# Two cross-attention layers: contexts loaded behind the due stack of keys, maxima twenty ahead, rows signalled by half, Wo loaded first

## The chip, the cores and the metric

One NeuronCore of a Trainium2 chip runs the whole program. The metric is the device time of one execution in microseconds (us). The engines are named as the profile names them: PE (TensorE: matrix products), DVE (VectorE), ACT (ScalarE), POOL (GpSimd) and SP (SyncE, which here only issues DMAs). Each engine executes its own instructions in order and waits for the others by semaphores.

## What is computed

Two cross-attention layers over the same context of 1601 positions, in float32. Four batches, 256 queries, width 512, 32 heads of 16.

```python
# layer 0: low-rank additions to each weight, 8 key heads shared by 32 query heads
q = x @ (Wq + 2 Aq Bq);  k = ctx @ (Wk + 2 Ak Bk);  v = ctx @ (Wv + 2 Av Bv)
att = softmax(q k^T / 4) v                       # per head
x = x + att @ (Wo + 2 Ao Bo)
# layer 1: 32 key heads, biases, a mask over the context, and a layer norm
q = x Wq^T + bq;  k = ctx Wk^T + bk;  v = ctx Wv^T + bv
att = softmax(where(mask, q k^T / 4, -inf)) v
y = x + att Wo^T + bo
x = (y - mean(y)) / sqrt(var(y) + 1e-5) * ln_g + ln_b
```

## The kernel before

**Units.** A unit is four heads of one batch: 32 units in layer 0, then 32 in layer 1, eight for each batch. A unit has three kinds of inner work on PE. Its 32 *maxima* (`max`, line 909) multiply 128 queries by 402 keys into one of three ring banks, and DVE reduces each to one number a query. Its 26 *scores* (lines 929 and 934: 13 tiles of up to 124 keys, two halves) are exponentiated by ACT into `p_sb`. Its 13 *values* (line 952) multiply those by the value heads. The two halves of a score or a maximum use rows 0 to 63 and 64 to 127 of the array, two heads each.

**Rows of maxima.** The maximum is subtracted inside the product. When all 32 maxima of a unit are reduced, DVE collects them, PE turns them into rows (`turn m`, line 916), DVE casts the rows, and SP copies them by four small DMAs into `q_stack`, as two extra rows of each half (line 1398). The first score of the unit waits for all four (`s_m[u % 3]`).

**Stacks of keys.** `k_stack` holds three stacks; a stack serves two units in layer 0 and one in layer 1. Keys are projected from the context on PE (`k`, line 840), split by ACT and POOL, written to `k_dram` (line 1361) and loaded as a stack by six DMAs of 200 KB into 16 partitions each (line 1383), and in layer 1 two more for the mask's rows (line 1389). The stack of unit u + 2 is issued at the entry of unit u, behind a wait for the last scores of the stack three before it. Scores and maxima wait for all of a stack.

**Contexts.** `ctx_sb` holds one context in four pieces (three of 992 KB, one of 226 KB). When the last product that reads a piece has been issued, its successor's load is put into SP's order at once (`done`, line 171, to `load_ctx`, line 1297). There are seven changes of context: three within layer 0, the fourth into layer 1, and three within layer 1.

**The order.** `Plan` writes one list of steps, from which every engine takes its own. It keeps a rough clock of PE, DVE and ACT. The next maximum goes first if the count of maxima lags behind a lead: 32 for each unit entered or begun, plus `LEAD`. A maximum of a unit may be placed once its stack has been put into the list; the list knows nothing of how long a stack takes to land. Background products (`k`, `v`, `q`, `o`) go between by due times. All DMAs stand in one queue, SP's.

**The beginning.** Layer 0's weights are folded with their low-rank factors on PE and DVE (`fold`, line 823) in the order k, q, v, o. Factors share two places of `att_t` and `att` (`lora_slot`), so those of Wo follow the fold of Wq. Wo itself is loaded from the list, behind the first stack.

Of the kernel before, what the change touches and what calls it, by code (L numbers as in the profile page):

```python
# [22 lines left out]
class Plan:  # L23
# [4 lines left out]
    def __init__(self, B, UB, QT, KT, NT, CT, NC, NM, CHUNKS, LEAD, RING, chunks_of_keys):  # L28
# [25 lines left out]
        self.todo, self.writes = [], []  # L54
# [39 lines left out]
    def read(self):  # L94
        name, self.unread = self.unread, None
        kind = name[0]
# [182 lines left out]
    def turn(self, entry):  # L279
# [37 lines left out]
    def prologue(self):  # L317
# [7 lines left out]
        self.step("load w", "wo")  # L325
        self.step("load lora", "o")
# [50 lines left out]
    def ready(self, entry):  # L377
# [88 lines left out]
    def load_stack(self):  # L466

        self.step("stack", self.next_stack)
        self.stacked, self.next_stack = self.next_stack, None

    def score(self, s, half):
        u, i = divmod(s, self.NT)
        n = 2 * s + half
        self.enter("half", half, self.score_free[n % 2])
# [6 lines left out]
        self.write_keys(s)  # L481

# [29 lines left out]
    def main(self):  # L512
        NT, CHUNKS = self.NT, self.CHUNKS
        total, s, half, places = self.UNITS * NT, 0, 0, 6
        while self.values_done < total:
# [10 lines left out]
            score_wait = max(0.0, self.score_free[(2 * s + half) % 2] - self.begins("half", half)) if score else None  # L526
# [60 lines left out]
    NORM = {"sums": 950, "variance": 200, "root": 0, "centre": 620, "inverse": 200, "normalise": 620}  # L587
# [8 lines left out]
def cross_attention_pair(nc, x, xT, ctxT, mask, w0, w1, out):  # L596
# [32 lines left out]
    LEAD = 12  # L629
# [41 lines left out]
    with ctx:  # L671
# [40 lines left out]
        lora_a = att_t[0:RANK, :, :].rearrange("p k s -> p (k s)")  # L712
        lora_b = att[0:RANK, :, :].rearrange("p q h -> p (q h)")
# [28 lines left out]
        s_w = {n: sem(f"s_w_{n}") for n in ("a0", "b0", "a1", "b1", "wq", "wk0", "wv0", "wo", "wk1", "wv1", "wq1", "wo1",  # L742
# [6 lines left out]
        s_m = [sem(f"s_m{i}") for i in range(3)]  # L749
# [14 lines left out]
        lora_slot = {"k": 0, "q": 1, "v": 0, "o": 1}  # L764
# [36 lines left out]
        def lora_loaded(e, n):  # L801
            s = lora_slot[n]
            e.wait_ge(s_w[f"a{s}"], 16 if n in "kq" else 32)
            e.wait_ge(s_w[f"b{s}"], 16 if n in "kq" else 32)
# [10 lines left out]
        def tensor(engine):  # L815
            e = Once(engine)
            for kind, *a in steps:
                if kind == "fold":
# [5 lines left out]
                                  lora_a[:, s * H + k * P:s * H + (k + 1) * P], lora_b[:, s * H:s * H + w],  # L824
# [94 lines left out]
                elif kind == "score":  # L919
# [6 lines left out]
                    e.wait_ge(s_m[u % 3], 64 * (u // 3 + 1))  # L926
# [149 lines left out]
        def vector(engine):  # L1076
# [8 lines left out]
            for kind, *a in steps:  # L1085
# [32 lines left out]
                elif kind == "read turn q":  # L1118
# [4 lines left out]
                    if u >= 3:  # L1123
                        e.wait_ge(s_m[u % 3], 64 * (u // 3))
# [21 lines left out]
                elif kind == "read turn m":  # L1146
                    u, = a
                    e.wait_ge(s_made["turn m"], u + 1)
                    if u >= 2:
                        e.wait_ge(s_m[(u - 2) % 3], 64 * ((u - 2) // 3 + 1))  # L1150
# [136 lines left out]
        def sync(engine):  # L1287
            e = Once(engine)

            def load_lora(n):  # L1290
                s = lora_slot[n]
                if n in "vo":
                    e.wait_ge(s_made["fold"], fold_count["k" if n == "v" else "q"])
                engine.dma_start(lora_a[:, s * H:(s + 1) * H], w0[f"A{n}T"]).then_inc(s_w[f"a{s}"], 16)
                engine.dma_start(lora_b[:, s * H:s * H + widths[n]], w0[f"B{n}"]).then_inc(s_w[f"b{s}"], 16)
# [9 lines left out]
            def load_xt(b):  # L1305
                if b >= 2:
# [11 lines left out]
            engine.dma_start(wv0[:, :, :], by_tile(w0["Wv"])).then_inc(s_w["wv0"], 16)  # L1318
            e.wait_ge(s_x_rows, X_ROWS)
# [14 lines left out]
            for kind, *a in steps:  # L1334
                if kind == "load lora":
                    load_lora(a[0])
                elif kind == "load w":
                    engine.dma_start(wo[:, :, :], by_tile(w0["Wo"])).then_inc(s_w["wo"], 16)
# [53 lines left out]
                elif kind == "read turn m":  # L1392
                    u, = a
                    e.wait_ge(s_taken["turn m"], u + 1)
                    for half in range(2):
                        for part in range(2):
                            at, of = 64 * half + XROW + 1 + part, ROWS // 2 * (2 * half + part)
                            engine.dma_start(raw(q_stack[at:at + 1, u % 3, :, :]).rearrange("o j (q n) -> o (j q) n", n=P),
                                             raw(m_turned[of:of + ROWS // 2, u % 2, :])).then_inc(s_m[u % 3], 16)
# [48 lines left out]
```

## Time and profile before

| | us |
|---|---|
| median of three runs | 1794.33 |
| lowest and highest | 1787.55 and 1794.78 |
| the profiled execution | 1788.64 |
| its span, first to last instruction | 1786.9 |
| PE busy | 1696.2 (95%) |
| DVE busy | 1256.7 (70%) |
| ACT busy | 1022.5 (57%) |

The profile is one execution. Its views are the page, the waits by releaser, the chain of work that ended last, the order in time of one engine, and windows, which give busy time, count of instructions, granted clock and DMA share for chosen stretches. Ends of PE's instructions are modelled, so PE's idle time is best read from starts.

### The profile page before, as it was taken

Reading aid. Unit: us, or ns where it says so; the run is one execution under the profiler, and the core shown is the slowest. Engines: PE = TensorE matmul, PEld = TensorE weight load, DVE = VectorE, ACT = ScalarE, POOL = GpSimd, SP = SyncE. Lnnn points to the kernel's source line nnn. Section 1 sums busy time; section 2 is a strip of 40 time slices with the busy share of each in tenths; the row PEclk is TensorE's granted clock in tenths of the full one; section 3 lists DMA queues with packets and bytes.
Section 4 is the critical chain, followed back from the end, with each engine's and each line's share of the span. In section 5 each row is a group of like instructions: output and inputs, shape, how many; then the busy total and the mean of one; then the engine's idle time right before and its main releaser. Section 6 shows DMA issues by size and latency. Waiting matters only on the chain.

```text
span 1786.9 us, 43754 instructions
## 1 busy us (share of the span) xinstructions
PE 1696.2 (95%) x18340; PEld 1193.5 (67%) x18340; DVE 1256.7 (70%) x2743; ACT 1022.5 (57%) x1896; POOL 176.3 (10%) x260
## 2 busy tenths in 40 slices
PE   6799999999999999999999999998999989999996
PEld 4566666676656766665667777776777677777663
DVE  2667776777758788776765776776777767777661
ACT  0056665666656666665655655665666656666554
POOL 2010121102120001121201100000000000000000
PEclk9799999999999999999999999999999999999997
DMA  8832335212353222224433444442554245344310
GB/s 203 234 81 48 66 84 151 48 32 72 84 151 66 30 48 62 63 84 125 101 42 77 85 80 106 58 58 42 104 86 57 38 64 118 44 59 58 46 25 13
DMA packets 65029, 138.12 MB, mean 77 GB/s; under 512 B 12540, under 2 KB 49436, under 8 KB 64832
## 3 DMA queue, kind: packets, MB, share of 16 engines
q1 hardware_dynamic: 64832, 135.33, 37.6%
q8 instruction: 144, 2.36, 0.6%
q14 instruction: 53, 0.43, 0.1%
HBM read 97.84 MB, written 34.89 MB: 74 GB/s over the span
## 4 chain that ended last, share of the span: by engine, by line
PE 86%; DMA 5%; DVE 3%; ACT 2%; SPq 2%; issue 1%; POOL 0%; DVEq 0%; ACTq 0%; POOLq 0%
PE value L952 21%; PE ring L909 13%; PE work L840 12%; PE work L860 11%; PE score L934 8%; PE score L929 8%; PE work L885 3%; PE work L990 3%; DMA k_stack<-k_dram 2%; PE ring L897 2%; PE work L868 1%; DVE chunk_max L1130 1%; ACT p_sb L1028 1%; DMA ctx_sb<-ctxT 1%; PE ring L962 1%
## 5 line engine op out<-in xcount | busy, mean ns | idle before, releaser
L1028 ACT ACTIVATE p_sb<-score 124x512 f32<-124x512 f32 (+1 forms) x1664 | 931.8, 598 | 639.8 <-PE score L934 317.7
L1130 DVE TENSOR_REDUCE chunk_max<-ring 128x1 f32<-128x402 f32 x2048 | 1055.8, 569 | 202.3 <-PE ring L909 187.8
L909 PE MATMUL ring<-k_stack,q_stack 64*128 64x402 f32 x2048 | 780.6, 454 | 16.3 <-DMA k_stack<-k_dram 10.5
L952 PE MATMUL value<-p_sb,v_sb 124*32 124x256 f32 x6656 | 422.5, 389 | 0.2 <-ACT p_sb L1028 0.2
L909 PEld LDWEIGHTS ring<-k_stack,q_stack 64*128 64x128 f32 x2048 | 356.9, 188 | 86.4 <-DVE chunk_max L1130 32.3
L934 PE MATMUL score<-q_stack,k_stack 64*124 64x256 f32 (+1 forms) x1664 | 362.3, 324 | 23.8 <-DMA q_stack<-few_rows 15.4
L929 PE MATMUL score<-q_stack,k_stack 64*124 64x512 f32 (+1 forms) x832 | 381.3, 503 | 1.9 <-ACT p_sb L1028 1.5
L860 PE MATMUL work<-wv,ctx_sb 64*124 64x128 f32 x3840 | 371.3, 278 | 3.1 <-issue 1.6
L860 PEld LDWEIGHTS work<-wv,ctx_sb 64*124 64x124 f32 x3840 | 341.2, 185 | 13.3 <-PE work L860 7.1
L840 PE MATMUL work<-ctx_sb,wk 64*128 64x402 f32 x1280 | 309.2, 518 | 6.2 <-DMA ctx_sb<-ctxT 4.9
L952 PEld LDWEIGHTS value<-p_sb,v_sb 124*32 124x32 f32 x6656 | 190.9, 111 | 160.7 <-issue 54.0
L934 PEld LDWEIGHTS score<-q_stack,k_stack 64*124 64x124 f32 (+1 forms) x1664 | 238.9, 184 | 79.6 <-ACT p_sb L1028 32.6
L929 PEld LDWEIGHTS score<-q_stack,k_stack 64*124 64x124 f32 (+1 forms) x832 | 144.3, 183 | 78.7 <-ACT p_sb L1028 42.7
L840 PEld LDWEIGHTS work<-ctx_sb,wk 64*128 64x128 f32 x1280 | 150.4, 189 | 31.0 <-issue 9.4
L1256 POOL CAST k_parts<-full 128x402 fp32r<-128x402 f32 x80 | 41.6, 520 | 634.8 <-ACT full L1039 623.3
L1267 POOL CAST q_nat<-full 128x512 fp32r<-128x512 f32 x32 | 19.7, 617 | 824.5 <-DVE full L1115 666.5
L885 PE MATMUL work<-wq,xt_sb 64*128 64x128 f32 x1024 | 94.3, 290 | 5.3 <-ACT v_sb L1050 2.1
L885 PEld LDWEIGHTS work<-wq,xt_sb 64*128 64x128 f32 x1024 | 81.7, 193 | 16.1 <-PE work L885 6.8
L1125 DVE CAST q_stack<-ring 128x512 fp32r<-128x512 f32 x64 | 44.0, 689 | 50.8 <-PE ring L897 48.5
L990 PE MATMUL work<-wo,att_t 64*128 64x512 f32 x256 | 77.8, 624 | 0.8 <-ACT att_t L1060 0.6
L1258 POOL TENSOR_TENSOR k_parts<-full,k_parts 128x402 fp32r<-128x402 f32 x80 | 77.3, 966 | 6.4
L1050 ACT ACTIVATE v_sb<-work 124x512 f32<-124x512 f32 (+2 forms) x100 | 38.4, 455 | 58.1 <-PE work L860 48.8
(66 smaller groups left out, 553.4 us busy)
## 6 DMA issues: line engine op xcount, KB each, us to landing
k_stack<-k_dram SPq DMA_DIRECT2D x288, 200.1 KB
k_dram<-k_parts SPq DMA_DIRECT2D x60, 402.0 KB, 2.7
ctx_sb<-ctxT SPq DMA_DIRECT2D x24, 992.0 KB, 6.9
k_dram<-k_parts SPq DMA_DIRECT2D x20, 395.0 KB, 3.3
q_stack<-few_rows SPq DMA_DIRECT2D x256, 2.0 KB
wq<-l_Wq SPq DMA_DIRECT2D x2, 1024.0 KB, 12.7
xt_sb<-xT SPq DMA_DIRECT2D x4, 512.0 KB, 13.0
wo<-l_Wo SPq DMA_DIRECT2D x2, 1024.0 KB, 9.0
```

The source lines that it names most:

```text
L840: done = engine.matmul(work[:, n, 0:MW], w[rows, k, col * P:(col + 1) * P], ctx_sb[rows, k, lo:lo + MW], start=(p == 0), stop=(p == 2 * KT ...
L860: done = engine.matmul(work[0:TT, n, j * P:(j + 1) * P], ctx_sb[rows, k, t0:t0 + TT], w[rows, k, col * P:(col + 1) * P], start=(p == 0), s ...
L885: done = engine.matmul(work[:, n, 0:P], xt_sb[rows, z % 2, k, n * P:(n + 1) * P], wq[rows, k, col * P:(col + 1) * P], start=(p == 0), stop ...
L909: engine.matmul(ring[bank_of["max", u, half, m]][:, 0:MW], q_stack[rows, u % 3, j, q * P:(q + 1) * P], k_stack[rows, 2 * (z % 3) + (u % 2 ...
L929: engine.matmul(score_bank[n % 2][0:tn, :], k_stack[rows, slot + u % 2, t0:t0 + tn], q_stack[rows, u % 3, :, :].rearrange("p j q -> p (j q)"),
L934: done = engine.matmul(score_bank[n % 2][0:tn, j * S:(j + 1) * S], k_stack[rows, slot + j, t0:t0 + tn], q_stack[rows, u % 3, j, :], start= ...
L952: done = engine.matmul(value_bank[32 * j:32 * j + 32, 0:S], v_sb[0:tn, seq % 2, i, head * VW:head * VW + 32], p_sb[0:tn, (2 * n + j % 2) % ...
L990: done = engine.matmul(work[:, n, :], att_t[rows, k, n * P:(n + 1) * P], wo[rows, k, :], start=(p == 0), stop=(p == 2 * KT - 1))
L1028: engine.activation(p_sb[0:tn, n % PLACES, :], score_bank[n % 2][0:tn, :], ACT.Exp, scale=SCALE).then_inc(s_exp, 1)
L1125: engine.tensor_copy(q_stack[:, u % 3, :, :].rearrange("d j q -> d (j q)"), ring[bank_of["turn q", u]][:, :]).then_inc(s_taken["turn q"], 1)
L1130: engine.tensor_reduce(chunk_max[:, u % 2, half, m // NM, m % NM:m % NM + 1], ring[bank_of["max", u, half, m]][:, 0:MW], AX.X, ALU.max)\
L1258: engine.tensor_tensor(dst[:, 1, :], one, dst[:, 0, :], ALU.subtract).then_inc(s_part, 1)
```

## The change

Five edits in one.

- *Contexts.* `done` no longer puts a load into the list but into `ctx_loads`. `load_stack` empties that behind the stack it has just put into the list; `score` empties it too whenever no stack is due. A product may read a piece four tiles of scores after its load was put into the list, not two.
- *Lead.* `LEAD` is 20, not 12. The plan's clock now also counts a score as ready only 4.5 us after its unit's maxima are turned (`rows_at`).
- *Rows.* `s_m` has a semaphore for each half; a score waits for the two copies of its own half.
- *Root.* In the layer norm the square root on ACT follows the two centring steps, and two empty steps (`time`) stand between it and the inverse on DVE.
- *Wo first.* The factors of Wo have a place of their own, in the second half of `xt_sb`, and they and Wo are loaded in the fixed part of SP's program, ahead of the constant rows of `k_stack`. The load of the second x waits for the fold of Wo.

```diff
@@ done: what follows the last reader of a piece of context @@
-                    self.ctx_now[c], self.ctx_since[c] = z + 1, self.now
-                    self.step("load ctx", z + 1, c)
+                    self.ctx_now[c], self.ctx_since[c] = z + 1, None
+                    self.ctx_loads.append((z + 1, c))
@@ ready @@
-            return all(self.ctx_now[c] == z and (z == 0 or self.ctx_since[c] + 2 <= self.now) for c in chunks)
+            return all(self.ctx_now[c] == z and (z == 0 or self.ctx_since[c] is not None and self.ctx_since[c] + 4 <= self.now) for c in chunks)
@@ load_stack @@
         self.stacked, self.next_stack = self.next_stack, None
+        self.load_ctx()
+
+    def load_ctx(self):
+        for z, c in self.ctx_loads:
+            self.step("load ctx", z, c)
+            self.ctx_since[c] = self.now
+        self.ctx_loads = []
@@ score @@
-        self.enter("half", half, self.score_free[n % 2])
+        self.enter("half", half, max(self.score_free[n % 2], self.rows_at[u]))
...
         self.write_keys(s)
+        if self.next_stack is None:
+            self.load_ctx()
@@ turn @@
+        if kind == "turn m":
+            self.rows_at[name[1]] = max(self.vector_free, end + self.HOP) + 4500
@@ read: the layer norm's steps @@
-                self.slow += [("variance", b), ("root", b)]
-                self.slow += [("centre", b, r) for r in range(self.QT)] + [("inverse", b)]
+                self.slow += [("variance", b)] + [("centre", b, r) for r in range(self.QT)]
+                self.slow += [("root", b), ("time",), ("time",), ("inverse", b)]
@@ prologue @@
-        self.step("load w", "wo")
-        self.step("load lora", "o")
@@ cross_attention_pair @@
-    LEAD = 12
+    LEAD = 20
...
+        lora_a.append(xt_sb[0:RANK, 1, 0:2, :].rearrange("p k s -> p (k s)"))
+        lora_b.append(xt_sb[0:RANK, 1, 2:4, :].rearrange("p k s -> p (k s)"))
...
-        lora_slot = {"k": 0, "q": 1, "v": 0, "o": 1}
+        lora_slot = {"k": 0, "q": 1, "v": 0, "o": 2}
@@ tensor: score @@
-                    e.wait_ge(s_m[u % 3], 64 * (u // 3 + 1))
+                    e.wait_ge(s_m[u % 3][half], 32 * (u // 3 + 1))
@@ sync: load_xt, and the fixed part @@
             def load_xt(b):
+                if b == 1:
+                    e.wait_ge(s_made["fold"], fold_count["o"])
...
             engine.dma_start(wv0[:, :, :], by_tile(w0["Wv"])).then_inc(s_w["wv0"], 16)
+            load_lora("o")
+            engine.dma_start(wo[:, :, :], by_tile(w0["Wo"])).then_inc(s_w["wo"], 16)
             e.wait_ge(s_x_rows, X_ROWS)
```

Three places show what this does to the order of instructions. In the rows of the order, line numbers of the changed kernel are some 14 to 18 higher.

PE at the first score of unit 52 in layer 1. The rows with 113 keys are the last scores of unit 51, line 885 is a query projection, line 916 the turn of maxima. Before:

```order
L868 MATMUL work<-wv,ctx_sb 113x128
L934 MATMUL score<-q_stack,k_stack 113x256 x2
L909 MATMUL ring<-k_stack,q_stack 128x402
L868 MATMUL work<-wv,ctx_sb 113x128 x3
L934 MATMUL score<-q_stack,k_stack 113x256 x2
L885 MATMUL work<-wq,xt_sb 128x128 x16
L916 MATMUL ring<-ident,m_nat 16x128
L909 MATMUL ring<-k_stack,q_stack 128x402
L934 MATMUL score<-q_stack,k_stack 124x256 x2
L909 MATMUL ring<-k_stack,q_stack 128x402
L934 MATMUL score<-q_stack,k_stack 124x256 x2
L952 MATMUL value<-p_sb,v_sb 32x256 x20
```


The changed kernel, around the same turn of unit 52 (line 930 there; 923 is a maximum, 874 a value projection, 948 a score, 966 a value):

```order
L923 MATMUL ring<-k_stack,q_stack 128x402
L948 MATMUL score<-q_stack,k_stack 124x256 x2
L923 MATMUL ring<-k_stack,q_stack 128x402
L966 MATMUL value<-p_sb,v_sb 32x256 x16
L930 MATMUL ring<-ident,m_nat 16x128
L948 MATMUL score<-q_stack,k_stack 124x256 x2
L923 MATMUL ring<-k_stack,q_stack 128x402
L948 MATMUL score<-q_stack,k_stack 124x256 x2
L923 MATMUL ring<-k_stack,q_stack 128x402
L874 MATMUL work<-wv,ctx_sb 124x128 x8
L948 MATMUL score<-q_stack,k_stack 124x256 x2
L923 MATMUL ring<-k_stack,q_stack 128x402
```


Before, the turn stands one maximum ahead of unit 52's first score. In the changed kernel it stands among the scores of unit 51; the last of these, the tile of 113 keys, follows 39 rows behind it.

SP at the second change of context, in layer 0. `ctx_sb` is a piece of a context, `k_stack<-k_dram` a stack, `q_stack` the rows of maxima. Before:

```order
L1302 DMA ctx_sb<-ctxT 128x4x496
L1361 DMA k_dram<-k_parts 128x2x402 x2
L1398 DMA q_stack<-few_rows 1x4x128 x4
L1302 DMA ctx_sb<-ctxT 128x4x496 x2
L1302 DMA ctx_sb<-ctxT 128x4x113
L1361 DMA k_dram<-k_parts 128x2x402
L1361 DMA k_dram<-k_parts 128x2x395
L1383 DMA k_stack<-k_dram 16x2x1601 x6
L1308 DMA xt_sb<-xT 128x4x256
```


The changed kernel:

```order
L1318 DMA ctx_sb<-ctxT 128x4x496
L1379 DMA k_dram<-k_parts 128x2x402 x2
L1416 DMA q_stack<-few_rows 1x4x128 x4
L1318 DMA ctx_sb<-ctxT 128x4x496 x2
L1318 DMA ctx_sb<-ctxT 128x4x113
L1379 DMA k_dram<-k_parts 128x2x402
L1379 DMA k_dram<-k_parts 128x2x395
L1401 DMA k_stack<-k_dram 16x2x1601 x6
L1326 DMA xt_sb<-xT 128x4x256
```


The sequence of copies is the same; three pieces of the context stand ahead of the stack in both. The third and the fourth change read alike, apart from the place of one group of row copies.

SP at the sixth change of context, in layer 1 (1389 and 1407: the mask's rows). Before:

```order
L1383 DMA k_stack<-k_dram 16x2x1601 x6
L1389 DMA k_stack<-few_rows 1x2x1601 x2
L1398 DMA q_stack<-few_rows 1x4x128 x4
L1383 DMA k_stack<-k_dram 16x2x1601 x6
L1389 DMA k_stack<-few_rows 1x2x1601 x2
L1302 DMA ctx_sb<-ctxT 128x4x496 x2
L1398 DMA q_stack<-few_rows 1x4x128 x4
L1302 DMA ctx_sb<-ctxT 128x4x496
L1302 DMA ctx_sb<-ctxT 128x4x113
L1383 DMA k_stack<-k_dram 16x2x1601 x6
L1389 DMA k_stack<-few_rows 1x2x1601 x2
```


The changed kernel:

```order
L1401 DMA k_stack<-k_dram 16x2x1601 x6
L1407 DMA k_stack<-few_rows 1x2x1601 x2
L1416 DMA q_stack<-few_rows 1x4x128 x4
L1318 DMA ctx_sb<-ctxT 128x4x496 x2
L1401 DMA k_stack<-k_dram 16x2x1601 x6
L1407 DMA k_stack<-few_rows 1x2x1601 x2
L1416 DMA q_stack<-few_rows 1x4x128 x4
L1318 DMA ctx_sb<-ctxT 128x4x496
L1318 DMA ctx_sb<-ctxT 128x4x113
L1401 DMA k_stack<-k_dram 16x2x1601 x6
L1407 DMA k_stack<-few_rows 1x2x1601 x2
```


Before, two pieces stood behind a stack and two between stacks, behind row copies. In the changed kernel the first two stand directly ahead of the same stack. At the seventh change the changed kernel has two pieces, row copies and the two other pieces ahead of one stack.

On PE, 13 to 16 maxima stand between the entry of a unit of layer 1 and the first maximum on the stack issued there, where it was 17 to 23; mean 13.3 and 20.0.

## Rows read from the trace of the kernel before

**Rows 1.** The page: busy engines, and the granted clock in 40 slices.

```profile
PE 1696.2 (95%) x18340; PEld 1193.5 (67%) x18340; DVE 1256.7 (70%) x2743; ACT 1022.5 (57%) x1896; POOL 176.3 (10%) x260
...
PEclk9799999999999999999999999999999999999997
```

**Rows 2.** Waits by releaser: us in total, times, longest us.

```profile
PE score L934 <- DMA q_stack<-few_rows: 15.4, 7, 3.9
PE ring L909 <- DMA k_stack<-k_dram: 10.5, 3, 3.8
PE work L823 <- DMA att<-l_Bo: 10.3, 1, 10.3
PE score L934 <- ACT p_sb L1028: 7.3, 5, 2.5
ACT rstd L1074 <- DVE rstd L1202: 6.2, 1, 6.2
PE work L840 <- DMA ctx_sb<-ctxT: 4.9, 3, 2.7
```

**Rows 3.** The chain around the first score of unit 52: start us, us, what.

```profile
1459.23 1.60 DMA q_stack<-few_rows
1460.97 0.54 PE score L934
```

**Rows 4.** Waits of SP's queue, line of the stack's loads; columns of rows 2.

```profile
SPq L1383 <- PE score L934: 54.9, 23, 5.1
```

**Rows 5.** Windows, line L909: 31 stretches from stack issue to first maximum, summed.

```profile
sum 486.48, PE 211.35 PEld 98.91; mean PE 6.82 PEld 3.19
```

**Rows 6.** SP in order of time, unit 50's stack: start us, us, what.

```profile
1350.88 2.64 SPq L1383 DMA_DIRECT2D k_stack<-k_dram  x6
```

**Rows 7.** Windows behind it: length, busy (x count), clock, DMA share, GB/s.

```profile
1350.90:1361.90 11.00, 10.73 (x149) 8.16 (x146) 8.88 (x21) 6.97 (x13) 1.58 (x3) 1.00 0.86 116
1361.90:1362.90 1.00, 0.87 (x13) 0.67 (x11) 1.00 (x3) 0.73 (x2) 0.00 (x0) 1.00 0.02 8
```

**Rows 8.** The chain at the stack of unit 35, issued behind key writes.

```profile
950.50 0.37 SPq L1383
...
954.00 9.64 DMA k_stack<-few_rows
```

**Rows 9.** Windows, line L909: the 12 us behind a stack issue, two of 31.

```profile
1218.91:1230.91 12.00, 4.14 (x8) 1.88 (x8) 0.72 0.74 106
...
1613.97:1625.97 12.00, 6.31 (x18) 2.92 (x18) 1.00 0.79 106
```

**Rows 10.** SP's issues in order of time at the second change of context.

```profile
289.51 1.54 SPq L1302 DMA_DIRECT2D ctx_sb<-ctxT  x3
...
293.26 4.75 SPq L1383 DMA_DIRECT2D k_stack<-k_dram  x6
```

**Rows 11.** The chain there: the last copy of the stack of unit 10.

```profile
297.54 12.95 DMA k_stack<-k_dram
```

**Rows 12.** SP's issues in order of time at the first change of context.

```profile
75.80 0.93 SPq L1302 DMA_DIRECT2D ctx_sb<-ctxT  x2
...
84.90 2.77 SPq L1383 DMA_DIRECT2D k_stack<-k_dram  x6
```

**Rows 13.** The chain there: the last load of a context.

```profile
88.18 12.86 DMA ctx_sb<-ctxT
```

**Rows 14.** PE in order of time: fold of Wo, later first key product.

```profile
55.42 7.16 PE L823 MATMUL work<-att,att_t 16*128 16x512 f32 x8 [10.32 <-DMA att<-l_Bo]
...
88.47 0.57 PE L840 MATMUL work<-ctx_sb,wk 64*128 64x402 f32 x1
```

**Rows 15.** SP's issues in order of time: the first stack.

```profile
39.97 2.67 SPq L1383 DMA_DIRECT2D k_stack<-k_dram  x6
```

**Rows 16.** Windows: eight stretches at half clock, one and the sum.

```profile
1459.94:1466.77 6.83, 5.79 (x47) 2.90 (x48) 0.75 (x2) 1.08 (x2) 0.00 (x0) 0.50 0.93 129
...
sum 44.38, PE 38.67 PEld 23.39 DVE 17.05 ACT 17.47 POOL 1.91; mean PE 4.83 PEld 2.92 DVE 2.13 ACT 2.18 POOL 0.24
```

More of the change, by code:

```diff
@@ L53, in __init__ @@
         self.ctx_now, self.ctx_since, self.chunk_product = [0] * NC, [0] * NC, [None] * NC
-        self.todo, self.writes = [], []
+        self.rows_at = {}
+        self.todo, self.writes, self.ctx_loads = [], [], []
         self.stacked, self.next_stack = 1, None
@@ L525, in main @@
             score = s < total and s - self.values_done < places and turned
-            score_wait = max(0.0, self.score_free[(2 * s + half) % 2] - self.begins("half", half)) if score else None
+            score_wait = max(0.0, max(self.score_free[(2 * s + half) % 2], self.rows_at[u]) -
+                             self.begins("half", half)) if score else None
             lag = CHUNKS * (1 + (s + half / 2) / NT) + self.LEAD - sum(self.max_at)
@@ L585, in main @@
         assert not self.todo and self.current is None
-    NORM = {"sums": 950, "variance": 200, "root": 0, "centre": 620, "inverse": 200, "normalise": 620}
+    NORM = {"sums": 950, "variance": 200, "root": 0, "time": 0, "centre": 620, "inverse": 200, "normalise": 620}
     def norm(self):
@@ L711, in cross_attention_pair @@
         rstd = sb("rstd", [P, QT])
-        lora_a = att_t[0:RANK, :, :].rearrange("p k s -> p (k s)")
-        lora_b = att[0:RANK, :, :].rearrange("p q h -> p (q h)")
+        lora_a = [att_t[0:RANK, 2 * i:2 * i + 2, :].rearrange("p k s -> p (k s)") for i in range(2)]
+        lora_b = [att[0:RANK, i, :] for i in range(2)]
+        lora_a.append(xt_sb[0:RANK, 1, 0:2, :].rearrange("p k s -> p (k s)"))
+        lora_b.append(xt_sb[0:RANK, 1, 2:4, :].rearrange("p k s -> p (k s)"))
         mask_rows = p_sb[0:B, 0:4, :].rearrange("p a n -> p (a n)")[:, 0:T].bitcast(I32)
@@ L740, in cross_attention_pair @@
         s_x_rows = sem("s_x_rows")
-        s_w = {n: sem(f"s_w_{n}") for n in ("a0", "b0", "a1", "b1", "wq", "wk0", "wv0", "wo", "wk1", "wv1", "wq1", "wo1",
+        s_w = {n: sem(f"s_w_{n}") for n in ("a0", "b0", "a1", "b1", "a2", "b2", "wq", "wk0", "wv0", "wo", "wk1", "wv1", "wq1", "wo1",
                                             "rows", "cols", "mask", "x")}
@@ L748, in cross_attention_pair @@
         s_kx = [sem(f"s_kx{i}") for i in range(3)]
-        s_m = [sem(f"s_m{i}") for i in range(3)]
+        s_m = [[sem(f"s_m{i}{half}") for half in range(2)] for i in range(3)]
         s_out = sem("s_out")
@@ L802, in lora_loaded @@
             s = lora_slot[n]
-            e.wait_ge(s_w[f"a{s}"], 16 if n in "kq" else 32)
-            e.wait_ge(s_w[f"b{s}"], 16 if n in "kq" else 32)
+            e.wait_ge(s_w[f"a{s}"], 32 if n == "v" else 16)
+            e.wait_ge(s_w[f"b{s}"], 32 if n == "v" else 16)
             e.wait_ge(s_w[{"k": "wk0", "q": "wq", "v": "wv0", "o": "wo"}[n]], 16)
@@ L1123, in vector @@
                     if u >= 3:
-                        e.wait_ge(s_m[u % 3], 64 * (u // 3))
+                        for half in range(2):
+                            e.wait_ge(s_m[u % 3][half], 32 * (u // 3))
                     engine.tensor_copy(q_stack[:, u % 3, :, :].rearrange("d j q -> d (j q)"),
@@ L1149, in vector @@
                     if u >= 2:
-                        e.wait_ge(s_m[(u - 2) % 3], 64 * ((u - 2) // 3 + 1))
+                        for half in range(2):
+                            e.wait_ge(s_m[(u - 2) % 3][half], 32 * ((u - 2) // 3 + 1))
                     engine.tensor_copy(m_turned[:, u % 2, :], ring[bank_of["turn m", u]][0:2 * ROWS, 0:P])\
@@ L1291, in load_lora @@
                 s = lora_slot[n]
[L1292 to L1295, printed above, removed]
+                if n == "v":
+                    e.wait_ge(s_made["fold"], fold_count["k"])
+                engine.dma_start(lora_a[s], w0[f"A{n}T"]).then_inc(s_w[f"a{s}"], 16)
+                engine.dma_start(lora_b[s][:, 0:widths[n]], w0[f"B{n}"]).then_inc(s_w[f"b{s}"], 16)
             def load_ctx(z, c):
@@ L1336, in sync @@
                     load_lora(a[0])
-                elif kind == "load w":
-                    engine.dma_start(wo[:, :, :], by_tile(w0["Wo"])).then_inc(s_w["wo"], 16)
                 elif kind == "load layer 1":
@@ L1398, in sync @@
                             engine.dma_start(raw(q_stack[at:at + 1, u % 3, :, :]).rearrange("o j (q n) -> o (j q) n", n=P),
-                                             raw(m_turned[of:of + ROWS // 2, u % 2, :])).then_inc(s_m[u % 3], 16)
+                                             raw(m_turned[of:of + ROWS // 2, u % 2, :])).then_inc(s_m[u % 3][half], 16)
                 elif kind == "normalise":
```

2 lines of the change are left out of this document (1 added, 1 removed).

## Prediction

> **What bounds the kernel now.** The page comes first: PE is busy for 95% of a span of 1786.9 us, and its clock row shows 9 (2.4 GHz) in nearly every slice [rows 1]. So a gain or a loss must be a hole in PE's stream, or the half clock (1.2 GHz) behind one. The waits, sorted by releaser, name PE's long holes [rows 2]: scores of layer 1 for their rows of maxima (15.4 us in 7 waits; 7.3 us in 5 more stand under ACT), maxima for a stack of keys (10.5 us in 3), the fold of Wo for its factors (10.3 us), key products for a context (4.9 us). The chain then shows what a hole is made of.
>
> Unit 52 is the pattern of the first kind [rows 3]: the last of its four row copies is issued at 1459.23 and lands 1.60 us later, and the score starts at 1460.97. The order says why: the maxima of unit 52 are turned one maximum ahead of its first score.
>
> The profiled execution took 1788.64 us, 5.7 below the median of the runs (1794.33). The sum is made against it and carried over at the end. 0.5% (9 us) is about what a measurement of this kernel tells from no change.
>
> **Twenty maxima ahead.** LEAD goes from 12 to 20. By the order the maxima of a unit are now turned about half a unit ahead of its first score, so the row waits go: 15.4 us at least, 22.7 with those under ACT [rows 2]. With a microsecond for turns that now share a visit of PE I take **-24**, from -15 to -28. The half clock behind these holes comes below.
>
> The price is at the other end. A unit's first maximum needs its whole stack. In layer 1 a stack may be issued when the scores of three stacks back are done, which is at the entry of the unit two before; SP waits there (54.9 us in 23 waits [rows 4]). None of this moves. But by the order 20 maxima stand on PE between that entry and the first maximum on the new stack (17 to 23 over 31 units), and 13 now in nearly every unit: the 32 of the next unit, less the 20 made ahead, and one. Scores there go from 16 to 11 and pieces of value projections from 16 to 10, so the stretch shrinks as a whole.
>
> Three numbers decide. (a) From a stack's issue to its first maximum PE takes 486.48 / 31 = 15.7 us now [rows 5]; 13/20 of it is 10.2. (b) From issue to landing: a stack issued at 1350.88 [rows 6] keeps the DMA engines 86% busy for 11.0 us, and then 2% [rows 7]; one issued from 950.50, behind two key writes, landed at 954.00 + 9.64 = 963.64, after 13.1 us [rows 8]. I take 12. (c) By a second road: in the 12 us after issue PE begins 8 to 18 maxima [rows 9], 14.8 on the mean of 31 windows; so it has 13 behind it after 13/14.8 x 12 = 10.5 us. PE, which came 3.7 us late on the mean, now comes 1.5 to 1.8 us early, and it works in order: it waits with everything queued behind that maximum (scores, and so ACT; maxima, and so DVE). 31 units x 1.8 = 56 us. Two units issue their stack late today, behind key writes as in rows 8: some 4 us more each. At the last two changes of context two pieces come directly ahead of a stack: some 5 us each. That makes 74; ACT and DVE catch up while PE stands and are less in the way later, for which I take off 12. **+62**, from +25 (most of it hidden) to +85.
>
> **Contexts behind the stack.** Loads are held back only while a stack is due and not yet issued; else they go out at the next score. With maxima further ahead a stack seldom has to be held, so the list is mostly emptied at once. The order shows it: at the second, third and fourth change of context three loads still stand ahead of the stack. At the second the trace has the loads at 289.51 and the stack at 293.26 [rows 10], with its last copy landing at 297.54 + 12.95 = 310.49 and PE waiting for it [rows 11]. SP now reaches the loads earlier, since it no longer waits for the turn of maxima first, but PE comes earlier too. Of 10.5 us 6 to 7 should stay: **-4**, from -10 to +4.
>
> The first change of context does what its words say. Two loads at 75.80 go behind the stack of 84.90 [rows 12]. Today the last two loads (992 and 226 KB) follow that stack, which lands about 11.5 us after issue, at 96.4; they land at 88.18 + 12.86 = 101.04 [rows 13], 4.6 us later. Two of 992 KB need 1.63 times that and land at 103.9. The first key product, which starts at 88.47 today [rows 14], gets five more scores and some ten maxima ahead of it (about 5 us): a wait of 10.4 in place of 2.7. **+8**, from +2 to +11. That key products start four tiles after their load (not two) is within these 5 us.
>
> **Wo first.** PE folds Wo from 55.42, after 10.32 us of waiting, for 7.16 us [rows 14]. With Wo there early the fold follows the mask's turn at 45 and ends at 52. Next comes the first stack: issued at 39.97 today [rows 15], landed 12 later, and now behind 1.09 MB more; at the pace of 1.2 MB in 4.6 us that is 4 us. Maxima start at about 56, not at 62.6: **-7**, from -5 to -8. The load of the second x waits on SP for the fold, with no copy due behind it at that time.
>
> **Rows of each half.** A score of the first half stops waiting for two of four copies. With rows half a unit ahead nobody waits for them: 0. Two waits for one stand on DVE ahead of casts whose copies landed long before: 0.
>
> **Root later.** ACT waited 6.2 us once for the variance [rows 2]; two turns later it doesn't, and DVE gets two turns before it needs the root. Neither bounds the kernel: 0, from -3 to 0. Behind the last unit the same steps stand in the same order.
>
> **Clock.** Behind eight waits for rows and stacks stands a stretch at a granted clock of 0.50, 44.38 us in all, like the 6.83 us behind unit 52 [rows 16]. Half of it is lost: 22 us, 14 behind rows (which go), 8 behind stacks at the second to fourth change of context (which mostly stay). Of the new waits about ten should pass 3 us, as those eight did in the main, with 2 us lost behind each. **+6**, from -12 to +15.
>
> **Sum.** 62 - 24 - 4 + 8 - 7 + 6 = +41; 1788.6 + 41 = 1829.6. The runs' median lies 5.7 above the profiled run, within a scatter of 7.2; I add half: **1832**, 2.1% slower.
>
> **A rule that speaks for the change.** A stack's 1.2 MB move at 116 GB/s in the window of [rows 7]. The Trainium skill (page "DMA: Bandwidth & Descriptors", section "Anatomy of one DMA") fits one DMA with 2.0 us plus its bytes over 436 GB/s. By that fit, an estimate, a stack would be in place some 5 us after issue, no maximum would wait, and rival one would be the result. The rows of this case contradict it for these copies into 16 partitions, so it adds nothing to that rival's chance.
>
> **Rivals.** *One: the stacks are in time (faster).* If a stack lands within 10 us of issue, or PE takes over 12 us for the 13 maxima, the 62 and the 20 of clock vanish: 1788.6 - 24 - 4 + 8 - 7 - 14 = 1748; with a third of the waits left 1768; and up to 6 more on the runs' scale. For it: in four of the 31 windows PE begins only 8 to 12 maxima in 12 us. Against it: these four lie behind row waits or at half clock, both of which go; the others have 15.5, and the 13th comes at 10.1 us. It decides where the mean wait of a unit is under 0.5 us. *Two: they cancel (no change).* With 1 us a unit, more of it regained, and no more half clock than today, stacks cost 30: 1788.6 + 30 - 24 - 4 + 8 - 7 = 1792. *Three: the contexts really get behind the stacks,* which the order denies: 7 less, 1825. *Four: a late stack makes the next rows late too,* above 1868.
>
> **How the numbers follow.** Slower by stack waits 0.65, with a range of its own from 1804 to 1868 (its terms' ends, not all at once). Rival one 0.20, at 1748 to 1783. Rival two 0.12. Beyond 1868 0.03. The range takes in rival two and the slow part of rival one: 1776 to 1868. Faster by over 0.5% (below 1785) 0.20, within it 0.12, slower 0.68.
>
> **What will show it.** Right: PE's waits name stack transfers ahead of maxima with 40 us or more, in some 20 units of layer 1; row waits near 0; no wait for Wo's factors; one of 6 to 11 us for the first key product's context; stack waits still at the second to fourth change of context. Wrong: stack waits of layer 1 under 25 us, or as long, with other waits of PE shrunk by as much.

## The result and the profile after

The changed kernel takes **1834.05 us** (median of 4 runs, 1829.86 to 1838.64) against 1794.55 for the kernel before on the same chip: a ratio of 1.0226, 95% interval 1.0188 to 1.0265. It is slower by 1.9% to 2.7%. The forecast was 1832, slower. The profiled execution has a span of 1828.1 us, 41.2 more than before.

The page of the changed kernel: span, busy engines, granted clock in 40 slices, and the chain by engine:

```profile
span 1828.1 us, 43842 instructions
PE 1699.5 (93%) x18340; PEld 1200.1 (66%) x18340; DVE 1255.8 (69%) x2743; ACT 1020.4 (56%) x1896; POOL 175.8 (10%) x260
...
PEclk8799999999999999999999999989899999899999
...
PE 78%; DMA 11%; SPq 5%; DVE 2%; ACT 2%; issue 1%; POOL 0%; DVEq 0%; ACTq 0%; POOLq 0%
```

PE is busy for 1699.5 us where it was 1696.2 [rows 1]: no work was added, PE stands. The waits of the changed kernel say for what (us in total, times, longest us), and of SP's queue the line of the stack's loads:

```profile
PE ring L923 <- DMA k_stack<-few_rows: 56.7, 16, 9.1
PE ring L923 <- DMA k_stack<-k_dram: 11.8, 3, 5.4
PE work L854 <- DMA ctx_sb<-ctxT: 11.4, 2, 9.4
PE score L948 <- ACT p_sb L1042: 10.3, 10, 2.7
...
SPq L1401 <- PE score L948: 206.4, 24, 13.3
```

Beside [rows 2]: the scores' wait for rows and the fold's for Wo are gone. In their place maxima wait 56.7 us for stacks of layer 1 (their last two copies come from few_rows, those of layer 0 from k_dram), and the first key product 9.4 us for a context. SP stood 54.9 us in all at the stack's scores [rows 4]; now it stands 206.4, so it is ready before the scores of three stacks back are done. The point of issue has not moved; PE comes too early. One such unit, first in SP's order of issues and then in the chain (start us, us, what):

```profile
1575.49 2.64 SPq L1401 DMA_DIRECT2D k_stack<-k_dram  x6
```

```profile
1578.18 0.62 SPq L1407
1578.84 8.08 DMA k_stack<-few_rows
1586.92 0.14 issue
1587.05 0.59 PE ring L923
```

Issued at 1575.49, landed at 1586.92, 11.4 us later, and the maximum starts at once. Over the 31 stacks of layer 1 the last copy lands 12.1 us after the first issue on the mean, as before.

### The profile page after: what moved, and what is told of

Read it like the earlier page. It is cut to its first block, busy times and chain, and to the rows that moved or that the text cites. A ratio compares the mean times of both kernels' runs of the same rounds, so it can differ in the third digit from the quotient of the medians.

```text
span 1828.1 us, 43842 instructions
## 1 busy us (share of the span) xinstructions
PE 1699.5 (93%) x18340; PEld 1200.1 (66%) x18340; DVE 1255.8 (69%) x2743; ACT 1020.4 (56%) x1896; POOL 175.8 (10%) x260
## 4 chain that ended last, share of the span: by engine, by line
PE 78%; DMA 11%; SPq 5%; DVE 2%; ACT 2%; issue 1%; POOL 0%; DVEq 0%; ACTq 0%; POOLq 0%
PE value L966 20%; PE ring L923 12%; PE work L854 11%; PE work L874 10%; DMA k_stack<-few_rows 8%; PE score L943 7%; PE score L948 7%; PE work L899 3%; SPq L1401 3%; PE work L1004 3%; DMA k_stack<-k_dram 2%; PE work L882 2%; DVE chunk_max L1145 1%; PE ring L911 1%; PE ring L976 1%
## 5 line engine op out<-in xcount | busy, mean ns | idle before, releaser
L923 PE MATMUL ring<-k_stack,q_stack 64*128 64x402 f32 x2048 | 777.1, 457 | 73.9 <-DMA k_stack<-few_rows 56.7
L923 PEld LDWEIGHTS ring<-k_stack,q_stack 64*128 64x128 f32 x2048 | 350.3, 187 | 158.4 <-issue 94.7
L966 PE MATMUL value<-p_sb,v_sb 124*32 124x256 f32 x6656 | 429.4, 393 | 0.4 <-ACT p_sb L1042 0.4
L874 PE MATMUL work<-wv,ctx_sb 64*124 64x128 f32 x3840 | 376.6, 279 | 0.9
L943 PE MATMUL score<-q_stack,k_stack 64*124 64x512 f32 (+1 forms) x832 | 371.5, 499 | 1.8 <-ACT p_sb L1042 0.8
L948 PE MATMUL score<-q_stack,k_stack 64*124 64x256 f32 (+1 forms) x1664 | 355.0, 318 | 10.4 <-ACT p_sb L1042 10.3
L854 PE MATMUL work<-ctx_sb,wk 64*128 64x402 f32 x1280 | 303.3, 515 | 12.6 <-DMA ctx_sb<-ctxT 11.4
L899 PE MATMUL work<-wq,xt_sb 64*128 64x128 f32 x1024 | 90.5, 291 | 6.5 <-DVE full L1131 2.4
L1064 ACT ACTIVATE v_sb<-work 124x512 f32<-124x512 f32 (+2 forms) x100 | 38.3, 453 | 54.1 <-PE work L874 44.3
## 6 DMA issues: line engine op xcount, KB each, us to landing
wq<-l_Wq SPq DMA_DIRECT2D x2, 1024.0 KB, 11.2
```

What stands on the lines that cost most here:

```text
L854: done = engine.matmul(work[:, n, 0:MW], w[rows, k, col * P:(col + 1) * P], ctx_sb[rows, k, lo:lo + MW], start=(p == 0), stop=(p == 2 * KT ...
L874: done = engine.matmul(work[0:TT, n, j * P:(j + 1) * P], ctx_sb[rows, k, t0:t0 + TT], w[rows, k, col * P:(col + 1) * P], start=(p == 0), s ...
L899: done = engine.matmul(work[:, n, 0:P], xt_sb[rows, z % 2, k, n * P:(n + 1) * P], wq[rows, k, col * P:(col + 1) * P], start=(p == 0), stop ...
L923: engine.matmul(ring[bank_of["max", u, half, m]][:, 0:MW], q_stack[rows, u % 3, j, q * P:(q + 1) * P], k_stack[rows, 2 * (z % 3) + (u % 2 ...
L943: engine.matmul(score_bank[n % 2][0:tn, :], k_stack[rows, slot + u % 2, t0:t0 + tn], q_stack[rows, u % 3, :, :].rearrange("p j q -> p (j q)"),
L948: done = engine.matmul(score_bank[n % 2][0:tn, j * S:(j + 1) * S], k_stack[rows, slot + j, t0:t0 + tn], q_stack[rows, u % 3, j, :], start= ...
```

## Experiments

Two theories stood at the start. **S**: LEAD 20 leaves too few maxima between a stack's issue and its first use, so PE waits for the stack. **R**: the rest of the change costs it. A third, **L**: running so far ahead costs by itself, and the stack is only where PE happens to stand. All ratios are to the kernel before, which ran beside each; its medians were 1789.6, 1791.1 and 1790.4 us here, and 1794.6 beside the changed kernel. So a difference between kernels that did not run beside each other is taken from their ratios or from the spans of the profiled executions; 1% is 18 us.

### LEAD alone, both ways

```diff
-    LEAD = 20
+    LEAD = 12
```

> The changed kernel with LEAD back at 12 and all else of the change kept. Theory S (the stack's landing): LEAD 20 leaves 13 maxima between the issue of a layer-1 stack and the first maximum on it, which PE passes before the copies land; with 12 about 20 maxima stand there again (19 to 24 by the order), so the 56.7 us of waits for layer-1 stacks and most of the 12 us of extra half clock go, and some row waits come back (rows are turned 3 to 11 maxima ahead of their first score): 1775 to 1795 us, layer-1 stack waits under 8 us. Theory R (the rest of the change costs it: loads of contexts, Wo, rows of halves, other interleaving): 1820 to 1840 us, since all of that is still there.

Measured: **1764.19 us**, ratio 0.9867 (0.9834 to 0.9900). Its longest waits of PE; no line for a stack of layer 1 or for rows is left among them:

```profile
PE work L854 <- DMA ctx_sb<-ctxT: 11.9, 2, 9.5
PE ring L923 <- DMA k_stack<-k_dram: 9.4, 3, 4.5
PE score L948 <- ACT p_sb L1042: 8.9, 8, 2.7
```

The other way round, LEAD 20 in the kernel before:

> The kernel before with LEAD at 20 alone. Theory S: the waits for layer-1 stacks appear here too (45 to 65 us), row waits go (15 to 22 us), some ten stretches of half clock are added: 1820 to 1845 us. Theory R: only the row waits go and the rest stays, 1765 to 1795 us.

Measured: **1843.33 us**, ratio 1.0314 (1.0280 to 1.0348), and in its waits:

```profile
PE ring L909 <- DMA k_stack<-few_rows: 50.0, 19, 7.0
PE ring L909 <- DMA k_stack<-k_dram: 25.4, 6, 6.9
```

LEAD alone makes the loss, and without it the rest of the change is a gain of 1.3%. R falls. LEAD 20 also took the row waits away here (no line for rows is left), but at this price; six of its stack waits are in layer 0.

### Is it the landing?

In the first kernel each layer-1 copy carries 800 of its 1601 columns and leaves the others out; in the second each stack is loaded in two column halves, the first as soon as 7 of the 13 score tiles of the stack three back are done:

```diff
+                    cut = T if u < L0 else T // 2
...
-  ... dma_start(raw(k_stack[at:at + HD, 2 * g:2 * g + 2, :]), own)
+  ... dma_start(raw(k_stack[at:at + HD, 2 * g:2 * g + 2, 0:cut]), own[:, :, 0:cut])
```

```diff
...
-                        e.wait_ge(s_scores, 2 * NT * (last_of_stack(z - 3) + 1))
...
+                    for first, last in ((0, 7), (7, NT)):
...
+                            e.wait_ge(s_scores, 2 * NT * last_of_stack(z - 3) + 2 * last)
+                        cols = slice(first * TT, min(T, last * TT))
...
```

> The changed kernel, but each copy of a layer-1 stack carries only the first 800 of 1601 columns (the other half of the keys is left out and stays from an older stack), so the same six copies are issued at the same place and should land in some 6 to 7 us in place of 12. Theory S: layer-1 stack waits fall from 56.7 us to under 6 us and the time to 1755 to 1780 us. Rival L (twenty maxima ahead cost by themselves, through crowded banks or VectorE, and the stack is only what PE happens to stand at): 1815 us or more, with other waits of PE grown by what the stack waits lost.

> The changed kernel; each stack is loaded in two column halves, the first (868 columns) as soon as 7 of the 13 score tiles of the stack three back are done, the second where the whole stack is issued now (12 copies for 6, no change of order on any engine but SP's own copies). Theory S: only 733 columns are left to land behind the old point, some 5.5 to 7 us, in time for the 13th maximum: layer-1 stack waits under 8 us, 1755 to 1782 us, below the kernel before. If the copies are bound by their number and not by their bytes, the second half still takes 11 to 12 us and the time stays at 1825 to 1840 us. Rival L: 1815 us or more.

Measured: **1766.94 us**, ratio 0.9886 (0.9854 to 0.9918), and **1773.22 us**, ratio 0.9909 (0.9881 to 0.9938). The waits for layer-1 stacks, first with half the columns, then with stacks in two halves:

```profile
PE ring L923 <- DMA k_stack<-few_rows: 7.1, 3, 3.9
```

```profile
PE ring L923 <- DMA k_stack<-few_rows: 17.9, 4, 7.5
```

Same order, same LEAD, same place of issue: with the bytes halved the mean landing falls from 12.1 to 6.9 us and 61 us go, by the ratios. So it is the landing; L falls. The second kernel leaves nothing out and keeps three holes of 5.1 to 7.5 us (the fourth wait is 0.2). They are where neither half can go early: SP is held by key writes ahead of the stacks of units 35 and 37, and by contexts ahead of that of unit 47, until the old point of issue is there. For units 35 and 47 (the two halves go out together, x12):

```profile
923.50 14.97 SPq L1379 DMA_DIRECT2D k_dram<-k_parts  x4
938.52 5.70 SPq L1402 DMA_DIRECT2D k_stack<-k_dram  x12
...
1266.99 0.95 SPq L1318 DMA_DIRECT2D ctx_sb<-ctxT  x2
1267.98 5.79 SPq L1402 DMA_DIRECT2D k_stack<-k_dram  x12
```

### Where LEAD begins to cost

> The changed kernel with LEAD 16. By the order 13 to 20 maxima (mostly 17) stand between the issue of a layer-1 stack and the first maximum on it, where LEAD 20 has 13 and LEAD 12 about 20. Theory S says that the price is what is missing of the stack's 12 us and so goes to nothing at about 15 maxima, not evenly with LEAD: only the seven units with 13 to 15 maxima wait, 1 to 3 us each, 8 to 18 us in all: 1768 to 1785 us. A price that grows evenly with LEAD would give half way between 1764 and 1834, 1795 to 1803 us.

Measured: **1775.95 us**, ratio 0.9922 (0.9893 to 0.9950), with these waits:

```profile
PE ring L923 <- DMA k_stack<-few_rows: 7.7, 5, 3.9
PE ring L923 <- DMA k_stack<-k_dram: 6.4, 2, 3.8
```

LEAD 12, 16 and 20 stand at 0.987, 0.992 and 1.023. The first four steps cost some 10 us, the next four some 54. A price that grows evenly with LEAD is out; the stack waits of layer 1 go along with it (none, 7.7, 56.7 us).

### What took the row waits away?

At LEAD 12 rows are turned at least 3 maxima ahead of their first score (the last unit aside, which has no maxima behind it). The change has a planner's term for them, the time in rows_at, which the prediction passed over.

```diff
-            self.rows_at[name[1]] = max(self.vector_free, end + self.HOP) + 4500
+            self.rows_at[name[1]] = 0.0
```

> The changed kernel with LEAD 12, and a planner that doesn't know when the rows of maxima land (the time in rows_at set to 0), all else kept, rows of halves with a semaphore each too. Theory P (the planner's term is what removed the row waits): by the order the maxima of seven units are turned 1 or 2 maxima ahead of their first score again, the scores wait for rows 8 to 16 us with some half clock behind them: 1775 to 1788 us. Rival H (the semaphore of each half removed them): 1760 to 1768 us and no row waits.

Measured: **1786.69 us**, ratio 0.9979 (0.9950 to 1.0008), and the waits are back:

```profile
PE score L948 <- DMA q_stack<-few_rows: 12.3, 8, 2.7
```

The semaphore of each half, still in this kernel, did not remove them. The planner's term did, for some 20 us by the ratios, and LEAD 20 was not needed for it.

### Contexts at once

```diff
-                    self.ctx_now[c], self.ctx_since[c] = z + 1, None
-                    self.ctx_loads.append((z + 1, c))
+                    self.ctx_now[c], self.ctx_since[c] = z + 1, self.now
+                    self.step("load ctx", z + 1, c)
...
```

> The changed kernel with LEAD 12, and contexts loaded at once as in the kernel before (with its two tiles, not four, till their key products). Theory C (held back contexts cost more than they give): the first key product's wait falls from 9.5 us to about 3 us, stack waits at the second to fourth change of context stay at 9 to 11 us, so 1754 to 1760 us against 1764 of the same kernel with contexts held back. Rival: the key product's wait is only moved to the stack of its unit or to its own keys, 1762 to 1768 us.

Measured: **1751.19 us**, ratio 0.9769 (0.9712 to 0.9827), 13 us below the same kernel with contexts held back (12.6 by the spans), more than I expected. SP in the changed kernel, then here, at the first change of context:

```profile
78.69 2.77 SPq L1401 DMA_DIRECT2D k_stack<-k_dram  x6
81.50 2.15 SPq L1318 DMA_DIRECT2D ctx_sb<-ctxT  x4
```

```profile
69.18 0.93 SPq L1318 DMA_DIRECT2D ctx_sb<-ctxT  x2
78.28 2.77 SPq L1401 DMA_DIRECT2D k_stack<-k_dram  x6
81.09 0.97 SPq L1318 DMA_DIRECT2D ctx_sb<-ctxT  x2
```

And the waits here (those of the kernel with contexts held back stand above):

```profile
PE ring L923 <- DMA k_stack<-k_dram: 8.0, 2, 4.4
...
PE work L854 <- DMA ctx_sb<-ctxT: 3.0, 1, 3.0
```

The 3.0 us stand at the start of the program, at 11.2 us, where the kernel with contexts held back has 2.5. The wait of 9.5 us at the first change is gone altogether; I had expected some 3 to stay. The stretch at a granted clock of 0.50 around it goes from 17.1 us (from 83.1; PE busy 7.4) to 3.4 (from 81.3; all busy), which I had not counted; if half of the busy time there is lost, that is 2 us, an estimate. The hole of 1.8 us at the second change of context is gone too; why that one went I did not pursue.

### Wo first, alone, in the kernel before

```diff
...
+            load_lora("o")
+            engine.dma_start(wo[:, :, :], by_tile(w0["Wo"])).then_inc(s_w["wo"], 16)
             e.wait_ge(s_x_rows, X_ROWS)
...
```

> The kernel before with one part of the change alone: Wo and its factors loaded ahead of the first stack, the factors in a place of their own in the second x's buffer, whose load waits for the fold. Theory: the 10.3 us wait of the fold of Wo goes, and 4 us of it come back as a later first stack, some 7 us less (5 to 8): 1782 to 1786 us against about 1790. Rival: the prologue ends with the first stack and the first contexts whatever is loaded ahead, so the wait only moves: 1787 to 1793 us, with a new wait of the first maxima or key products as long as the old one.

Measured: **1784.54 us**, ratio 0.9967 (0.9943 to 0.9991): 6 us, with an interval from 2 to 10. PE there: the mask's turn, with the fold behind it and then the first maximum:

```profile
48.60 0.59 PE L1009 MATMUL ring<-ident,p_sb 13*124 13x13 f32 x4 [1.60 <-DVE p_sb L1098]
...
56.14 1.04 PE L909 MATMUL ring<-k_stack,q_stack 64*128 64x402 f32 x3
```

### The scores that wait for ScalarE

The prediction took the 7.3 us under ACT in [rows 2] for row waits. In the changed kernel they are 10.3. The kernel with LEAD 12 in order of time, ACT and one score of PE, at one of three holes of 2.1 to 2.7 us, each right behind a root (start us, us, operation):

```profile
1207.97 1.28 ACT L1088 ACT_TABLE_LOAD   x1
...
1209.27 0.20 ACT L1088 ACTIVATE rstd<-rstd 128x2 f32<-128x2 f32 x1
1209.49 1.28 ACT L1042 ACT_TABLE_LOAD   x1
...
1211.43 0.38 PE L948 MATMUL score<-q_stack,k_stack 64*124 64x256 f32 x1 [2.70 <-ACT p_sb L1042]
```

The root of a norm swaps ScalarE's tables (of functions) twice between two passes of exp. First I tried functions that might need no swap:

```diff
-                    engine.activation(rstd[:, :], rstd[:, :], ACT.Sqrt).then_inc(s_root, 1)
+                    engine.activation(rstd[:, :], rstd[:, :], ACT.Ln).then_inc(s_root, 1)
+                    e.wait_ge(s_root, 2 * b + 1)
+                    engine.activation(rstd[:, :], rstd[:, :], ACT.Exp, scale=-0.5).then_inc(s_root, 1)
...
```

> The changed kernel with LEAD 12, and the root of the norms by two activations, Ln and then Exp with scale -0.5, which gives the inverse too (one reciprocal less on VectorE). Theory A (the three scores that wait 2.4 to 3.0 us under ACT wait for the root's two table loads of 1.28 us, not for rows): with functions of one table the loads and those waits go, 8 to 11 us with the clock behind them: 1752 to 1758 us. If the compiler places a load ahead of Ln and of Exp all the same, nothing or a loss: 1763 to 1772 us. If rows are behind those waits they stay with or without loads.

Measured: **1762.99 us**, ratio 0.9838 (0.9780 to 0.9896), no gain over 1764. The swaps are still there:

```profile
1205.85 1.28 ACT L1088 ACT_TABLE_LOAD   x1
1207.15 0.20 ACT L1088 ACTIVATE rstd<-rstd 128x2 f32<-128x2 f32 x1
1207.37 1.28 ACT L1090 ACT_TABLE_LOAD   x1
```

### A version that beats both

LEAD 12, contexts at once, stacks in two halves; and then the same with a planner that knows of the swaps:

```diff
+            if name[0] == "root":
+                self.scalar_free = max(self.scalar_free, max(self.free)) + 2800
```

> The changed kernel with LEAD 12, contexts loaded at once, and each stack loaded in two column halves, the first as soon as 7 of 13 score tiles of the stack three back are done. At LEAD 12 no layer-1 stack is waited for; the two waits left for stacks at the third and fourth change of context (4.8 and 4.3 us holes with half clock behind them) should shrink to under 3 us each: 1742 to 1749 us against 1751. If the loads of contexts on the queue ahead of these stacks are what makes them late, and not the point of issue, the holes stay and so does 1751.

> As the kernel with LEAD 12, contexts at once and stacks in two halves, and a planner that counts the root of a norm as 2800 ns of ScalarE (two table loads of 1.28 us and the root), where it counted nothing. PE's work is then written so that maxima and value pieces stand where a score waited 2.4 to 3.0 us for ScalarE behind each of three roots. Theory A: those three waits go under 0.5 us each, 6 to 10 us less than without: 1734 to 1742 us. Rival: ScalarE is what paces these stretches and the time comes back behind them, 1742 to 1750 us.

Measured: **1735.04 us**, ratio 0.9697 (0.9655 to 0.9738), and **1725.21 us**, ratio 0.9644 (0.9609 to 0.9679), 3.6% faster than the kernel before. Waits of the first:

```profile
PE score L948 <- ACT p_sb L1042: 9.0, 8, 2.7
...
PE ring L923 <- DMA k_stack<-k_dram: 1.3, 1, 1.3
```

and what the second has left:

```profile
PE score L950 <- ACT p_sb L1044: 0.7, 2, 0.5
```

(Line 950 there is line 948 of the others.) The halves were worth more than the 2 to 9 us expected. Both holes at changes of context went, and with them most of the half clock: behind the first change, seven stretches of 27.3 us in all are two of 6.8. The swaps still take ScalarE's time, but maxima and value pieces now stand on PE where a score waited: 10 us. The trace names the swaps ahead of each wait, and a planner that counts nothing more than them takes the waits away.

## Why the prediction was right, and where it was not

The forecast of the time and its cause held, partly because misses of both signs met. Term by term, on the profiled execution:

| term | predicted | in the trace after |
|---|---|---|
| stacks of layer 1 | +62 | +55 (56.7 for 1.6) |
| rows of maxima | -24 | -15 (15.4 gone) |
| scores under ACT | (in the rows) | +3 (10.3 for 7.3) |
| stacks, second to fourth change | -4 | +1 (11.8 for 10.5) |
| context of the first key product | +8 | +7 (9.4 for 2.7) |
| Wo first | -7 | -6 (first maximum 56.04, was 62.51) |
| clock behind holes | +6 | +3 |
| span | +41 | +41.2 |

The rows of the right column above the last add up to 48, 7 more than the span. PE's idle time, whole, tells where most of that is: it grew by 37.9 us (90.7 to 128.6) and the busy time by 3.3. For Wo PE stands 8.4 us less and not 6 (10.3 for the factors gone, 1.9 for a split come); its waits outside the table are 2.4 us less, and its gaps of under 0.15 us 1.7 less.

**The stacks.** The landing of 12 us held (12.1), and so did the price of what stands ahead of a stack. Units 35 and 37, issued behind key writes, and 47 and 56, with contexts ahead, wait 26.0 us together, where I had 25 (four times 1.8, and 18). Their waits, each in a window around it (at 961, 1026, 1310 and 1558 us):

```profile
PE ring L923 <- DMA k_stack<-few_rows: 6.6, 1, 6.6
PE ring L923 <- DMA k_stack<-few_rows: 6.5, 1, 6.5
PE ring L923 <- DMA k_stack<-few_rows: 9.1, 1, 9.1
PE ring L923 <- DMA k_stack<-few_rows: 3.8, 1, 3.8
```

What failed is the time of the other 27 units. I scaled PE's way from issue to first maximum to 10.2 us, by the second road 10.5, alike for all, and took 1.8 us of wait for each, 49 in all. In the trace PE gets there, ahead of any wait, after 313.03 / 27 = 11.6 us on the mean (windows, line L923, summed as in [rows 5]):

```profile
sum 313.03, PE 122.01 PEld 56.41; mean PE 4.52 PEld 2.09
```

That is what a stack takes to land there (11.7), so on the mean nothing is missing. But it runs from 7.0 to 16.8 us: 12 of the 27 come 0.8 to 5.1 us too early and wait 30.7 us, and 15 do not wait. That 56.7 / 31 is 1.83, near my 1.8, is luck, and 16 units show a wait, not some 20. So the gross was 74 by my count and 57 in the trace. The 12 taken off for ACT and DVE catching up offset most of that, and they are hardly in the trace: PE waits 3.3 us less for DVE's reductions, but 3.4 more for other work of DVE. So two errors of opposite sign met in the 62.

**The rows.** The mechanism was right for 15.4 us, but two things were wrong. The 7.3 us under ACT were almost all table swaps (1.9, 2.4 and 2.5 us, each right behind a root), not rows; one of the eight stretches at half clock that I put behind rows and stacks, from 1692, stands behind such a swap. And I gave the whole gain to LEAD, since the order shows the turns half a unit ahead; I did not ask what the planner's new term would do by itself. At LEAD 12 it removes the same waits without LEAD's price.

**Contexts.** That they are held back at the first change alone was read rightly from the order, and 9.4 us lie in the forecast 6 to 11. The step "6 to 7 of 10.5 us should stay" failed: all stayed (3.0, 5.4 and 3.4 us, where it was 3.6, 3.8 and 3.1), it seems since PE arrives as much earlier as SP does. The whole price of holding contexts back, 13 us at LEAD 12, is above my +4: the first wait (9.5), the hole at the second change (1.8), and the half clock around the first wait (some 2).

**Wo.** Right in size, wrong in place. I had the fold start at 45 and the 4 us come back as a later first stack. In the trace the mask's turn itself comes 4 us later (48.49 for 44.51), behind a query product that starts 1.85 us later and takes 4.25 us where it took 2.42. Before, and in the changed kernel:

```profile
37.62 2.42 PE L885 MATMUL work<-wq,xt_sb 64*128 64x128 f32 x32 [0.56 <-DVE full L1117]
```

```profile
39.47 4.25 PE L899 MATMUL work<-wq,xt_sb 64*128 64x128 f32 x32 [2.43 <-DVE full L1131]
```

It runs at a granted clock of 0.50 (from 27.3 to 44.3), where before it ran at 1.00 (from 36.6). It starts later since it waits for a split, which waits on POOL for a key write. That write stands in the chain with 4.06 us, where the chain of before has 2.78 and 2.49, and Wo is in front of it on the queue; with Wo alone moved it takes 5.08. The stack is then in time. The chain of the changed kernel there:

```profile
33.08 4.06 DMA k_dram<-k_parts
...
48.49 0.60 PE ring L1023 x4
```

**Root.** The scores behind three roots wait 6.9 us before and 7.6 after, so the trace agrees with the 0 of the forecast; no run moves the root alone. That the old place held 7 us of waits I did not see.

**Clock.** The stretches at half clock from the first change of context to the last unit, summed, of the kernel before, the changed one, and the changed one with LEAD 12 (length, busy time of each engine):

```profile
sum 58.01, PE 52.20 PEld 33.95 DVE 22.86 ACT 21.81 POOL 1.91; mean PE 4.35 PEld 2.83 DVE 1.91 ACT 1.82 POOL 0.16
```

```profile
sum 85.35, PE 58.73 PEld 35.57 DVE 19.48 ACT 11.05 POOL 0.00; mean PE 4.19 PEld 2.54 DVE 1.39 ACT 0.79 POOL 0.00
```

```profile
sum 40.97, PE 28.23 PEld 22.40 DVE 17.54 ACT 12.74 POOL 0.00; mean PE 4.71 PEld 3.73 DVE 2.92 ACT 2.12 POOL 0.00
```

If half of PE's busy time there is lost, that is 26.1, 29.4 and 14.1 us, an estimate. So +3 for the change, and 15 of the 65 us that LEAD 20 costs against LEAD 12 in the changed kernel (spans 1828.1 and 1762.8). Ten of the new waits pass 3 us, as forecast. The prediction counted eight of the twelve stretches of the kernel before, and half of their length for what was lost.

**Open.** With LEAD 12 the change gives 25 us. The runs place some 20 with the planner's term and 6 with Wo, less 13 for the contexts: 13. The other 12 I can't place; the intervals of these runs leave 4 to 10 us open each.

## What to carry to other kernels

Work that runs ahead in order shortens the time between the issue of what it needs and its use: before you raise a lead, find the point from which each input can be loaded, count the work between it and the first use, and compare it with issue to landing, use by use and not on the mean: here PE came on the mean no earlier than the stack, and 12 of 27 units waited. Where the two are near each other, four steps can be nearly free and the next four cost five times as much. A wait named after an engine is worth opening in that engine's own order: the scores' wait for ScalarE was a table swap, which a planner can cover only if it counts it.

## What the runs showed of the hardware

A stack's copies are paid by their bytes: all columns (1.23 MB) land 12.1 us after issue and 800 of 1601 columns 6.9 us, which makes, as an estimate from these two, 119 GB/s and 1.7 us on top. The Trainium skill (page "DMA: Bandwidth & Descriptors", section "Anatomy of one DMA") fits one DMA with 2.0 us and 436 GB/s. The fixed part is near to it, the pace for these copies is not; but its fit is for a DMA that GpSimd issues, and these are six that SP issues, into 16 partitions each. So the rule that the prediction set against the rows was not one for such copies.

One table load on ScalarE takes 1.28 us, and the root starts 0.02 us behind it. The Trainium skill (page "ScalarE: Activation LUTs", section "What ACT_TABLE_LOAD costs") gives about 1283 ns for the load, as here, and 1380 ns of drain more for every switch, which no row here shows. The same page of the Trainium skill (section "Table sets: the hidden batching unit") names a set with both exp and ln, one load for the two; in the run with Ln and Exp a load stands ahead of each.
